# A four-layer graph network on one core: a reordered start of layer 0, and layer 3's attention scored by two relations first

## What was changed

In L0, PE takes the second half of head 0's product before it counts the edges, DVE forms head 0's dot products before it turns the counts, one mask (`far3`) is made later, six filling products go, and the second chunk of head 2 is multiplied in plain fp32 instead of split. In the first convolution of L3 the scores of relations 0 and 1 are formed while relation 2's product runs, its scores join later, one wide instruction for four heads where one per head stood, and the four high parts of the next convolution's first chunks are made ahead of the exponents instead of between them; weights and scores get buffers of their own. In the second convolution relations 0 and 1 are scored, exponentiated with their own lowest value, and summed into another bank while relation 2 is still being made; relation 2 follows alone, and both sums are scaled to a common lowest value and added. Buffers move to fit. The diff, without the longer removed blocks (they stand above):

```diff
-        SPLIT = [(L0W1[i, a], h) for i in range(FIRST, H0) for a in range(2) for h in range(2)]
+        SPLIT = [(L0W1[FIRST, 0], h) for h in range(2)]
+        SPLIT += [(L0W1[i, a], h) for i in range(FIRST + 1, H0) for a in range(2) for h in range(2)]
...
-        low3 = sb("low3", [P, 2])
+        low3 = sb("low3", [P, 3, H3])
+        run3 = sb("run3", [P, 8])
...
         def score3(v):
-            return by_parity(Hs[:, 1, :], v)
+            return Hs[:, :, :].rearrange("p a b -> p (a b)")[:, v % H3 * RN:(v % H3 + 1) * RN]
         def weight3(v):
-            return by_parity(tmp[:, 2, :], v)
+            return by_parity(elT[:, 2, :] if v % H3 < 2 else tmp[:, 2, :], v)
         def weight3_T(v):
-            return by_parity(Hs[:, 0, :], v)
-        def bank3(v, j):
-            return (SB, AC)[v % 2][:, j, 0:RN]
+            return by_parity(elT[:, v % H3 // 2, :], v)
+        early3 = Hs[:, :, :].rearrange("p a b -> p (a b)").rearrange("p (v n) -> p v n", v=H3)[:, :, 0:2 * P]
+        late3 = Hs[:, :, :].rearrange("p a b -> p (a b)").rearrange("p (v r n) -> p v r n", v=H3, r=REL)[:, :, 2, :]
...
             w1(0, 0, L0W1[0, 0], 0)
+            w1(0, 1, L0W1[0, 1], 0)
             count_edges()
-            w1(0, 1, L0W1[0, 1], 0)
             pe.wait_ge(ev("ld_bst"), 16 * 4)
             pe.transpose(SB[:, 1, 0:NB], bst, ident[0:NB, 0:NB]).then_inc(ev("bst"), 1)
-            keep_busy(6, SB[:, 0, :])
             spread(0)
...
+            def spread_early():
+                pe.wait_ge(ev("qk_out"), 1)
+                pe.wait_ge(ev("xr_out"), 2)
+                for v in range(H3):
+                    for r in range(2):
+                        last = pe.matmul(SB[:, v // 2, (v % 2 * 2 + r) * P:(v % 2 * 2 + r + 1) * P],
+                                         qkn[:, H3 + v, r:r + 1].broadcast_to((P, P)), ident[:, :], start=True, stop=True)
+                    if v % 2:
+                        last.then_inc(ev("spread_early"), 1)
+            def spread_late():
+                pe.wait_ge(ev("qk_out"), 2)
+                for v in range(H3):
+                    last = pe.matmul(AC[:, 1, v * P:(v + 1) * P], qkn[:, H3 + v, 2:3].broadcast_to((P, P)), ident[:, :],
                                      start=True, stop=True)
-                last.then_inc(ev("spread3"), 1)
+                last.then_inc(ev("spread_late"), 1)
...
-            last_product(lambda: xr_T(1))
-            xr_scores(1)
-            keep_busy(2, SB[:, 1, :])
-            pe.wait_ge(ev("xrT_out"), 2)
-            for h in range(2):
+            def late_half(h, a):
+                split_half(HP[:, h, 0:HALF], L3W[1, REL - 1, a], h, a == 0, a == 1)
+            def late_T(h):
                 pe.wait_ge(ev("xr_out"), REL + h)
+                pe.wait_ge(ev("xrT_out"), 2)
                 for k in range(3 * h, 3 * h + 3):
                     last = pe.transpose(block_of(TP, k), G[:, 2, k * P:(k + 1) * P], ident[:, :])
                 last.then_inc(ev("xrT"), 1)
-            keep_busy(4, SB[:, 1, :])
+            late_half(0, 0)
+            xr_T(1)
+            late_half(0, 1)
+            late_half(1, 0)
+            xr_scores(1)
+            late_half(1, 1)
+            spread_early()
+            late_T(0)
+            keep_busy(2, AC[:, 1, :])
+            late_T(1)
+            pe.wait_ge(ev("qk_out"), 1)
             for h in range(2):
                 pe.wait_ge(ev("xrT_out"), REL + h)
                 for k in range(3 * h, 3 * h + 3):
                     last = pe.matmul(AC[:, 0, 16:24], G[:, 3, k * P:(k + 1) * P], qk[:, k, :], start=k == 0, stop=k == KT - 1)
             last.then_inc(ev("qk_dot"), 1)
-            keep_busy(4, SB[:, 1, :])
-            for v in range(3):
-                spread3(v)
-            keep_busy(5, TP[:, 0, :])
+            keep_busy(2, TP[:, 0, :])
+            spread_late()
+            keep_busy(12, TP[:, 0, :])
             turn3(0)
...
+            turn3(1)
+            for v in range(H3):
+                sum3(v)
+                if v + 2 < H3:
+                    turn3(v + 2)
             keep_busy(8, SB[:, 0, :])
             transposes(5, tmp[:, 0, :])
             for r in range(REL - 1):
                 for a in range(2):
                     product_chunk((HP, SB)[r], 2, r, a)
+            def spread2(r0, r1, bank, n):
+                pe.wait_ge(ev("qk_out"), n)
+                for r in range(r0, r1):
+                    last = pe.matmul(bank[:, (r - r0) * P:(r - r0 + 1) * P], qkn[:, 9, r:r + 1].broadcast_to((P, P)), ident[:, :],
+                                     start=True, stop=True)
+                last.then_inc(ev("spread2"), 1)
+            def turn2(r0, r1, bank, n):
+                pe.wait_ge(ev("weights2"), n)
+                for r in range(r0, r1):
+                    last = pe.transpose(bank[:, (r - r0) * P:(r - r0 + 1) * P], weight3(H3)[:, r * P:(r + 1) * P], ident[:, :])
+                last.then_inc(ev("turned2"), 1)
+            def sum2(r0, r1, pair, h, n):
+                pe.wait_ge(ev("turned2_out"), n)
+                for r in range(r0, r1):
+                    last = pe.matmul(pair[:, h, 0:HALF], weight3_T(H3)[:, r * P:(r + 1) * P], half(G[:, r, :], h),
+                                     start=r == r0, stop=r == r1 - 1)
+                last.then_inc(ev("early_sum" if r0 == 0 else "summed_h"), 1)
             pe.wait_ge(ev("xr_out"), REL + 2)
...
+            xt_ready(4, 0)
+            dense(halves(HP), left_x, L3W[2, 2, 0], range(0, 3), True, False)
+            spread2(0, 2, AC[:, 0, :], 3)
+            xt_ready(4, 1)
+            dense(halves(HP), left_x, L3W[2, 2, 1], range(3, 6), False, True, None, "xr_half")
+            turn2(0, 2, AC[:, 1, :], 1)
+            keep_busy(2, SB[:, 1, :])
+            sum2(0, 2, TP, 0, 1)
+            spread2(2, 3, SB[:, 0, :], 4)
+            sum2(0, 2, TP, 1, 1)
+            keep_busy(5, SB[:, 1, :])
+            turn2(2, 3, SB[:, 1, :], 2)
+            keep_busy(2, AC[:, 1, :])
+            pe.wait_ge(ev("xr_out"), REL + 5)
+            for h in range(2):
+                sum2(2, 3, HP, h, 2)
...
             h_out(1, L0W1[1, 1])
-            hi_chunk(L0W1[2, 1])
...
             def exp3(v):
                 act.wait_ge(ev("lowest3"), v + 1)
-                if v >= 2:
-                    act.wait_ge(ev("turned3"), v - 1)
-                act.activation(weight3(v), score3(v), ACT.Exp, bias=low3[:, v % 2:v % 2 + 1], scale=-1.0).then_inc(ev("exped3"), 1)
+                act.activation(weight3(v), score3(v), ACT.Exp, bias=low3[:, 2, v:v + 1], scale=-1.0).then_inc(ev("exped3"), 1)
             def turned3_out(v):
                 act.wait_ge(ev("turned3"), v + 1)
-                if v >= 2:
-                    act.wait_ge(ev("summed3"), v - 1)
-                act.activation(weight3_T(v), bank3(v, 1), ACT.Copy).then_inc(ev("turned3_out"), 1)
+                act.activation(weight3_T(v), SB[:, v % 2, 0:RN], ACT.Copy).then_inc(ev("turned3_out"), 1)
...
             hi(L3W[1, 2, 0], 1)
+            xrT_out(1)
             hi(L3W[1, 2, 1], 1)
             for h in range(2):
                 if h == 0:
                 else:
                     act.wait_ge(used, L3W[1, 2, 1] + 1)
                 act.activation(half(G[:, 2, :], h), HP[:, h, 0:HALF], ACT.Copy).then_inc(ev("xr_out"), 1)
-                if h == 0:
-                    xrT_out(1)
             for h in range(2):
                 act.wait_ge(ev("xrT"), REL + h)
                 if h == 0:
                     act.wait_ge(ev("qk_dot"), 2)
                 act.activation(half(G[:, 3, :], h), TP[:, h, 0:HALF], ACT.Copy).then_inc(ev("xrT_out"), 1)
+            for a in range(2):
+                for h in range(2):
+                    hi(L3W[2, 0, a], h)
             exp3(0)
             exp3(1)
...
             for v in range(H3):
                 turned3_out(v)
                 if v + 2 < H3:
                     exp3(v + 2)
-                if v < H3 - 1:
-                    hi(L3W[2, 0, v // 2], v % 2)
-            hi(L3W[2, 0, 1], 1)
...
+                act.wait_ge(ev("lowest2"), 1)
+                act.activation(weight3(H3)[:, 0:2 * P], score3(H3)[:, 0:2 * P], ACT.Exp, bias=run3[:, 0:1], scale=-1.0)\
+                   .then_inc(ev("exped2"), 1)
...
-            exp3(H3)
-            turned3_out(H3)
+            act.wait_ge(ev("turned2"), 1)
+            act.activation(weight3_T(H3)[:, 0:2 * P], AC[:, 1, 0:2 * P], ACT.Copy).then_inc(ev("turned2_out"), 1)
+            act.wait_ge(ev("lowest2"), 2)
+            act.activation(weight3(H3)[:, 2 * P:RN], score3(H3)[:, 2 * P:RN], ACT.Exp, bias=run3[:, 3:4], scale=-1.0)\
+               .then_inc(ev("exped2"), 1)
+            act.activation(run3[:, 5:6], run3[:, 0:1], ACT.Exp, bias=run3[:, 3:4], scale=-1.0).then_inc(ev("rescale"), 1)
+            act.wait_ge(ev("turned2"), 2)
+            act.activation(weight3_T(H3)[:, 2 * P:RN], SB[:, 1, 0:P], ACT.Copy).then_inc(ev("turned2_out"), 1)
...
```

(102 more changed lines are left out.)

## The program it belongs to

```python
def rgat_conv(x, W, q, k, b, src, dst, etype, heads, out_ch, n_nodes):
    xr = jnp.einsum('nd,rdf->rnf', x, W)
    oi = xr[etype, dst]
    oj = xr[etype, src]
    qi = oi @ q
    kj = oj @ k
    alpha = jax.nn.leaky_relu(qi + kj, NEG_SLOPE)
    m = jax.ops.segment_max(alpha, dst, num_segments=n_nodes)
    e = jnp.exp(alpha - m[dst])
    z = jax.ops.segment_sum(e, dst, num_segments=n_nodes)
    a = e / (z[dst] + EPS)
    msg = (a[:, :, None] * oj.reshape(-1, heads, out_ch)).reshape(-1, heads * out_ch)
    out = jax.ops.segment_sum(msg, dst, num_segments=n_nodes)
    return out + b
```

## Where the time went without the edit

| | before |
|---|---|
| median of 3 runs | 456.34 us (456.27 to 457.62) |
| profiled execution: own time / span | 452.8 us / 450.9 us |
| PE busy | 424.2 us (94%) |
| DVE busy | 236.7 us (53%) |
| ACT busy | 138.3 us (31%) |
| granted PE clock, mean | 0.999 |
| DMA, mean | 245 GB/s |

### One profiled run, no edit

The page is one execution under the profiler, slowest core; times in us unless marked ns, Lnnn a source line. Parts: engine busy times, 40 slices in busy tenths (PEclk is TensorE's granted clock), DMA queues, the critical chain, the costliest instruction groups (busy, mean ns, idle before and its releaser), DMA issues.

```text
span 450.9 us, 6104 instructions
## 1 busy us (share of the span) xinstructions
PE 424.2 (94%) x2394; PEld 344.0 (76%) x2394; DVE 236.7 (53%) x524; ACT 138.3 (31%) x199; POOL 7.6 (2%) x19
## 2 busy tenths in 40 slices
PE   6797999999999999999999999998989999969994
PEld 3476778877866799998599979984456679968882
DVE  5569695778433587120154420053684556188743
ACT  2043444425112310000168821000224137256310
POOL 3000000000000000000000000000000000000000
PEclk9999999999999999999999999999999999999999
DMA  8999999999977409999990004583869919300000
GB/s 298 379 400 389 399 402 401 401 402 398 379 271 249 173 3 363 382 400 368 324 309 1 1 2 140 198 329 126 325 232 389 399 50 336 148 1 1 0 1 35
DMA packets 41619, 110.52 MB, mean 245 GB/s; under 512 B 4356, under 2 KB 4977, under 8 KB 41336
## 3 DMA queue, kind: packets, MB, share of 16 engines
q1 hardware_dynamic: 41160, 110.12, 66.0%
q10 hardware_dynamic: 432, 0.02, 0.1%
HBM read 109.74 MB, written 0.39 MB: 244 GB/s over the span
## 4 chain that ended last, share of the span: by engine, by line
PE 66%; issue 20%; DVE 9%; ACT 2%; DMA 1%; POOL 0%; ACTq 0%; POOLq 0%; DVEq 0%
PE AC L440 17%; PE AC L685 11%; PE HP L440 7%; PE TP L536 3%; PE AC L743 2%; PE HP L454 2%; PE HP L453 2%; PE HP L455 2%; PE HP L773 2%; PE SB L789 2%; PE TP L773 2%; PE AC L803 2%; PE SB L440 2%; PE TP L734 2%; PE SB L734 1%
## 5 line engine op out<-in xcount | busy, mean ns | idle before, releaser
L440 PE MATMUL AC<-raw,elT 128*128 128x384 f32 x256 | 85.6, 486 | 0.0
L1267 DVE TENSOR_TENSOR parts<-raw,parts 128x1152 fp32r<-128x1152 f32 x44 | 57.9, 1355 | 22.7 <-ACT parts L971 22.3
L440 PEld LDWEIGHTS AC<-raw,elT 128*128 128x128 f32 x256 | 47.2, 190 | 29.3 <-issue 0.4
L971 ACT ACTIVATE parts<-raw 128x1152 fp32r<-128x1152 f32 x44 | 49.3, 1158 | 8.1 <-PE HP L455 5.5
L685 PE MATMUL AC<-lay,raw 128*128 128x128 f32 x432 | 48.9, 275 | 0.0
L685 PEld LDWEIGHTS AC<-lay,raw 128*128 128x128 f32 x432 | 48.5, 192 | 0.2 <-issue 0.2
L453 PE MATMUL HP<-parts 128*128 128x384 f32 x108 | 38.6, 358 | 1.2 <-DVE parts L1272 0.6
L440 PE MATMUL HP<-raw,xT 128*128 128x384 f32 (+1 forms) x96 | 37.6, 540 | 0.1
L455 PE MATMUL HP<-parts 128*128 128x384 f32 x108 | 36.2, 335 | 0.0
L454 PE MATMUL HP<-parts 128*128 128x384 f32 x108 | 36.2, 335 | 0.0
L1291 DVE CUSTOM_DVE_ANT_0 tmp<-Hs,G 128x768 f32<-128x768 f32 (+1 forms) x24 | 20.9, 869 | 16.7 <-ACT Hs L1003 16.3
(11 more groups left out here) (218 smaller groups left out, 579.8 us busy)
## 6 DMA issues: line engine op xcount, KB each, us to landing
raw<-L_gnn_W_dram SPq DMA_DIRECT2D x42, 1152.0 KB, 12.3
raw<-L_gnn_W_type_dram SPq DMA_DIRECT2D x12, 1152.0 KB, 6.6
raw<-L_gnn_W_dram SPq DMA_DIRECT2D x16, 768.0 KB, 5.4
raw<-L_gnn_msg_W_dram SPq DMA_DIRECT2D x6, 1152.0 KB, 14.0
raw<-L_gnn_agg_W_dram SPq DMA_DIRECT2D x4, 1152.0 KB, 7.4
G<-L_gnn_a_src_dram SPq DMA_DIRECT2D x10, 384.0 KB, 11.1
G<-L_gnn_a_dst_dram SPq DMA_DIRECT2D x10, 384.0 KB, 12.6
raw<-L_gnn_W_dram SPq DMA_DIRECT2D x6, 384.0 KB, 6.0
```

Of the source, the lines that this page charges most:

```text
L440: last = pe.matmul(o, left(kt), w[:, j, a:b], start=start and j == 0, stop=stop and j == k - 1)
L971: act.activation(hi_of(k), half_of(k), ACT.Copy).then_inc(ev("hi_made"), 1)
L1267: dve.tensor_tensor(lo_of(k), half_of(k), hi_of(k).bitcast(F32), ALU.subtract).then_inc(ev("lo_made"), 1)
```

## Timing with the edit

Change in run time: -1.0%.

The changed kernel took 451.74 us, the median of four runs (451.16 to 451.98), against 456.3 us for the kernel before (455.02 to 457.62, four runs): a ratio of 0.9898, 95% interval 0.9868 to 0.9928. That is 4.6 us saved where 10.5 were forecast.

A forecast was written before the change was run, and what follows sets the result against it. The prediction took PE (94% busy) to bound the kernel. Gains of 5.5 us (start of L0), 2.7 and 3.5 us (L3's first and second convolutions) made 11.7 us, less about one: 445.8 us, range 442.5 to 450.5.

The forecast's parts named there:

- less about one: Whole kernel: about one us taken off the summed gains of 11.7 us, for collisions.
- Second convolution, 3.5 us forecast: L3, second convolution: two thirds of last product and scores go under relation 2's product; 3.5 us saved after added work.
- the two of 0.62: L3, second convolution: two added additions of 0.62 us, counted as cost beside about 1 us of rescaling.
- Start of L0, 5.5 us forecast: Start of L0: about 3.9 us from product first and dots beside counting, some 1.6 us from the plain chunk.
- kept to the end if the weight stream stays ahead of PE: L0: condition for the 5.5 us gained at its start to last to its end.
- strongest rival: L0 gains nothing as PE meets the weight stream, and early scores delay L3; about 458.5 us, slower given 0.03.
- the other half: L3: early scores on DVE delay the first convolution by more than the second saves; slower given 0.03.
- PE's busy time of 94%: Whole kernel: PE, 94% busy, is the bound; time is won only where it waits or does useless work.
- First convolution, 2.7 us forecast: L3, first convolution: first transpose about 1 us later, last sum read by DVE about 2.7 us sooner.
- the old spacing: L3, first convolution: heads' transposes come every 2.39 us at DVE's pace; early scoring leaves about 1.2 us per head.

## Afterwards

### Why the prediction was wrong

It forecast 445.8 us (442.5 to 450.5) as the sum of three gains: 5.5 us at the start of L0, 2.7 us in L3's first convolution, 3.5 us in its second, less about one. Measured were 451.74 us, 4.6 us less than before. The direction was right; two terms of three failed. At the full clock the three parts came to about 0.9 to 1.1, 0.8 and 3.5 us, some 5.3 together: an estimate added up from stretches of several executions, given below.

**Second convolution, 3.5 us forecast: right.** Scoring and summing two relations while the third is made shortened the stretch from relation 2's product to the last normalisation from 21.60 to 18.12 us. With that part alone in the old kernel the stretch took 18.13 us and the whole kernel 0.9913 of the time before (0.9885 to 0.9941), about 4 us. This is the main cause of the measured gain. The last product fell from 4.04 to 1.53 us, and the two additions that the new form needs took 1.27 us together, close to the two of 0.62 that were counted.

**Start of L0, 5.5 us forecast, about 0 to 1 measured: the main failure.** The step that failed is its condition, "kept to the end if the weight stream stays ahead of PE". PE did get its lead: head 1's transpose came at 36.10 instead of 41.17 us. But the stream did not stay ahead. From that transpose to the end of L0 the old kernel needs 115.16 us and the new one 120.31; with a third of the weight bytes of L0 taken away the new one needs 115.29 and the old one still 115.15. So the stream did not set the pace of the old kernel, but it was only just ahead, and a lead of PE ran into it. Without that limit the sum was right: with the lighter stream the first power row of the changed kernel came at 150.62 us, 5.71 us before the 156.33 of the old one.

This could have been read beforehand: DMA's share was at its top and the slices at 379 to 402 GB/s nearly throughout L0, and ACT already waited 1.35 and 1.08 us for weights at 60 and 72 us. The prediction named the case as one half of its strongest rival and gave a slower kernel 0.03; the other half, early scores that delay L3 by more than its second convolution saves, did not come. It leaned on PE's busy time of 94%. No row of PE in L0 shows a wait for DMA: in a split product the wait for weights shows on ACT, two engines ahead of PE. The Trainium skill, page "DMA: Bandwidth & Descriptors", section "Bandwidth", puts the ceiling of the fabric into on-chip memory at 435 GB/s and measures 425 GB/s for a transfer of 16 MB. The stream here stayed below both, at 378 to 402 GB/s.

The changed start alone measured 0.9978 (0.9943 to 1.0013), which can't tell a small gain from none. In the traces that kept the full clock through L0 the first power row came at 155.48 and 155.28 us with the changed start and at 156.33 and 156.30 us with the old one, about 0.9 to 1.1 us. In the profile of the changed kernel, which lost the clock at 52 to 56 us, that gain was gone (156.41).

**First convolution, 2.7 us forecast, 0.26 measured: mis-sized in two places; the clock took some more.** The sum had the first head's transpose about 1 us later than before, and each of the three heads behind it some 1.2 us sooner, the old spacing being taken as 2.39 us. The first transpose came 2.5 us later. The chain in the changed kernel (timeline of PE and DVE together):

```profile
393.79 0.88 DVE L1444 SCALAR_TENSOR_TENSOR Hs<-SB,qkn 128x256 f32<-128x256 f32 x2 [2.45 <-PE SB L872]
...
395.57 1.52 PE L935 MATMUL AC<-qk,G 128*128 128x8 f32 x12
...
398.94 0.17 DVE L1677 COPY qkn<-AC 128x8 f32<-128x8 f32 x1
399.17 1.21 PE L880 MATMUL AC<-ident,qkn 128*128 128x128 f32 x8 [1.53 <-DVE qkn L1677]
```

PE had relation 2's dots done at 397.09 us, and DVE took them at 398.94, after 5.1 us of scoring relations 0 and 1, which could begin only when the third product had ended. With 1.4 us of that scoring left out, the copy came 1.5 us sooner and the convolution ended at 42.43 us instead of 44.44 after the fourth power row.

The second place is the spacing. In the kernel before it is 2.39 us only while DVE still has a further head to score; the last step is 1.36 us. Transposes of the third and fourth head before:

```profile
404.19 0.55 PE L889 MATMUL SB<-ident,tmp 128*128 128x128 f32 x3 [0.86 <-DVE inv L1412]
...
405.55 0.49 PE L889 MATMUL AC<-ident,tmp 128*128 128x128 f32 x3
```

In the changed kernel with the lighter stream, which kept the clock at 1.00 here, the first and fourth transposes and the last read of sums were:

```profile
395.48 0.55 PE L893 MATMUL SB<-ident,elT 128*128 128x128 f32 x3 [0.79 <-DVE inv L1472]
...
399.27 0.49 PE L893 MATMUL SB<-ident,tmp 128*128 128x128 f32 x3
...
402.16 0.87 DVE L1695 SCALAR_TENSOR_TENSOR tmp<-HP,inv,bias 128x192 f32<-128x192 f32 x2
```

From the first transpose to the fourth it took 3.79 us against 6.13 before, 2.34 us less where about 3.6 were counted. The first transpose came 37.21 us after the fourth power row (358.27 us), 1.79 us later than before, and the last read 43.89 us after it. So the part is worth 0.81 us at the full clock.

The rest is clock. In the changed kernel's profile the granted clock was 0.54 and 0.61 at 400 to 404 us, and the 24 filling products ahead of the first transpose took 4.46 us instead of 2.84. DVE had the first weights ready at 403.78 us; the transpose stood behind these products until 404.47. That leaves the 0.26 us as profiled. Losing the clock here is not the new order's alone: with the changed start and the old convolutions it was 0.67 at 400 to 404 us, and this stretch took 45.38 us.

**The clock, which the prediction left out.** L1 took 143.56 us in the profiled execution before and 146.04 after, with the same instructions. Both in stretches of 2 us (span, busy time of PE, PEld, DVE, ACT, POOL, granted clock, DMA share, GB/s), before and then after:

```profile
264.00:266.00 2.00, 1.15 (x8) 0.94 (x9) 1.03 (x2) 0.95 (x2) 0.00 (x0) 1.00 0.00 0
266.00:268.00 2.00, 2.00 (x20) 2.00 (x19) 0.04 (x1) 0.00 (x0) 0.00 (x0) 1.00 0.00 0
```

```profile
262.00:264.00 2.00, 2.00 (x14) 1.56 (x13) 0.56 (x1) 0.00 (x0) 0.00 (x0) 0.90 0.02 4
264.00:266.00 2.00, 1.42 (x7) 1.14 (x6) 0.56 (x1) 0.77 (x2) 0.00 (x0) 0.50 0.00 0
266.00:268.00 2.00, 1.97 (x10) 1.68 (x9) 0.56 (x1) 0.21 (x1) 0.00 (x0) 0.50 0.00 0
```

A clock of 0.50 is the lower level, 1.2 GHz. Repeating the unchanged kernel gave 144.80 us for L1 and clocks of 0.989 to 0.993, so this comes and goes in unchanged kernels too. In eight profiled executions, all with the same instructions in L1, L1 took 143.53 to 143.56 us four times, 144.77 to 144.80 three times and 146.04 once. The profiled execution before kept the full clock and was 3.5 us under its median; the changed one lost the clock in three stretches and was at its median. So the profiled spans differ by 1.2 us and the medians by 4.6. In the changed kernel's profile 2.48 us of it stand in L1 and 0.55 us in the first convolution. Whether the change itself makes low stretches more frequent (0.983 to 0.987 in four executions against 0.989 to 0.993 in ten) is not settled. The unchanged kernel also showed 0.985, and the changed one 0.996 with an eased weight stream and 0.998 with the full stream and one DVE step left out.

### What to carry to other kernels

When PE paces a stage, ask how far its feeds are ahead before counting a gain there: a DMA share at its top, and small waits for weights on the engine that prepares them, meant here that the next bottleneck was within a few microseconds. Work moved ahead of a late operand helps only as long as its engine is free when that operand arrives; otherwise it stands in front of it in program order. A spacing read off the first steps of a loop need not hold for its last one. Compare two profiles stretch by stretch between fixed marks with the granted clock beside them, and profile the old kernel more than once before reading a difference of one per cent.

### What the runs showed of the hardware

The granted clock halved inside busy stages. After PE's 3.30 us without work ahead of 52.17 us the changed kernel had half the clock, and full clock again from 56 us:

```profile
50.00:52.00 2.00, 0.00 (x0) 0.00 (x0) 1.90 (x6) 0.00 (x0) 0.00 (x0) 1.00 1.03 402
52.00:54.00 2.00, 1.83 (x6) 1.83 (x7) 1.48 (x2) 0.28 (x1) 0.00 (x0) 0.50 1.02 393
54.00:56.00 2.00, 2.00 (x9) 2.00 (x9) 0.00 (x0) 0.03 (x1) 0.00 (x0) 0.65 1.04 396
56.00:58.00 2.00, 2.00 (x17) 2.00 (x16) 0.83 (x1) 2.00 (x2) 0.00 (x0) 1.00 1.01 396
```

In two other executions of the changed start PE waited 2.84 and 1.76 us at the same transpose, and the clock stayed at 1.00 from 46 to 56 us; the first is the changed kernel without one DVE step, the second the changed start alone:

```profile
50.96 0.33 PE L532 MATMUL SB<-ident,att 128*128 128x128 f32 x1 [2.84 <-DVE att L1347]
```

```profile
51.29 0.33 PE L530 MATMUL SB<-ident,att 128*128 128x128 f32 x1 [1.76 <-DVE att L1307]
```

The Trainium skill, page "TensorE: Matmul & The Clock Gate", section "What's actually happening", says that the clock follows how busy the array has lately been and has two levels; the rows agree with both levels. In L1 the clock fell at 264 to 272 us in four of eight executions with the same instructions. In the changed kernel's profile it was 0.90 already at 262 to 264 us, ahead of PE's wait of 0.58 us at 264.8 us; in the 28 us before, PE's longest wait was 0.18 us. That fall cost 2.48 us, those in three other executions 1.2 us each. What sets it off is not shown.

POOL's zeroing of 128x4608 elements (1.87 to 5.81 us) and a conversion on DVE that began at 1.96 us ran at the same time in both kernels with the lighter weight stream: the conversion took 5.58 us in each, against 1.70 us in the kernel before, where POOL had smaller work beside it.
